# Graph layer and expert layer on 8 cores: another order of the last products, and loads split into two partition halves

**Profiler page.** One profiled execution on the slowest core, in us unless ns is written; L12 is line 12 of the kernel. 1 busy time (PEld: TensorE's weight loads), 2 busy tenths in 40 slices (PEclk: granted clock), 3 DMA queues, 4 the chain that ended last, 5 costly groups with the idle time before them and its releaser, 6 DMA issues.

```text
span 85.5 us, 1193 instructions; the slowest of 8 cores (83.4 to 85.5 us)
## 1 busy us (share of the span) xinstructions
PE 75.8 (89%) x367; PEld 56.0 (65%) x367; DVE 52.9 (62%) x191; ACT 45.6 (53%) x89; POOL 26.7 (31%) x33
## 2 busy tenths in 40 slices
PE   4995999969999999999999925999998899799970
PEld 1331444748778788887788805999993695676760
DVE  1243064997797997978979953024667688846250
ACT  6004004985995959939679690035314438497400
POOL 4040046056075290650925700326204217000000
PEclk9999999999999999999999999569999999999999
DMA  0879999999999999999999763000000000000011
GB/s 15 242 110 264 298 264 343 323 343 276 312 279 334 310 340 274 306 323 309 308 311 298 226 235 112 18 0 8 0 0 0 0 0 0 4 0 0 8 61 61
DMA packets 6898, 14.78 MB, mean 173 GB/s; under 512 B 1374, under 2 KB 2028, under 8 KB 6764
## 3 DMA queue, kind: packets, MB, share of 16 engines
q1 hardware_dynamic: 6892, 14.71, 57.0%
HBM read 14.45 MB, written 0.26 MB: 172 GB/s over the span
## 4 chain that ended last, share of the span: by engine, by line
PE 29%; SPq 26%; DMA 22%; DVE 11%; ACT 5%; issue 3%; POOL 1%
DMA adj_raw<-in_adj_dram 22%; SPq L301 8%; SPq L290 8%; SPq L298 5%; SPq L293 5%; PE banks L827 4%; PE banks L929 4%; PE banks L752 3%; PE banks L756 3%; PE banks L760 3%; DVE adj_lo L497 3%; PE banks L893 3%; PE banks L841 2%; ACT z_raw L408 2%; DVE work L515 2%
## 5 line engine op out<-in xcount | busy, mean ns | idle before, releaser
L752 PE MATMUL banks<-adj_hi,z_hi 128*128 128x512 f32 (+1 forms) x64 | 25.2, 393 | 3.5 <-DVE z_lo L545 2.7
L760 PE MATMUL banks<-adj_lo,z_hi 128*128 128x512 f32 (+1 forms) x64 | 24.2, 378 | 0.0
L402 ACT ACTIVATE adj_hi<-adj_raw 128x1024 fp32r<-128x1024 f32 (+1 forms) x16 | 15.1, 951 | 13.0 <-DMA adj_raw<-in_adj_dram 12.7
L756 PE MATMUL banks<-adj_hi,z_lo 128*128 128x512 f32 (+1 forms) x64 | 21.1, 375 | 0.0
L497 DVE TENSOR_TENSOR adj_lo<-adj_raw,adj_hi 128x1024 fp32r<-128x1024 f32 (+1 forms) x16 | 17.3, 1088 | 5.2 <-ACT adj_hi L402 5.1
L752 PEld LDWEIGHTS banks<-adj_hi,z_hi 128*128 128x128 f32 x64 | 12.8, 199 | 6.7 <-issue 3.4
L348 POOL TENSOR_TENSOR z_lo<-z_raw,z_hi 128x512 fp32r<-128x512 f32 x7 | 9.0, 1292 | 22.8 <-DVE z_hi L522 22.8
L343 POOL TENSOR_TENSOR rstd<-var,mhalf 128x4 f32<-128x4 f32 (+1 forms) x10 | 11.7, 1170 | 13.6 <-DVE var L534 13.4
L408 ACT ACTIVATE z_raw<-z_raw,shift,rstd 128x128 f32<-128x128 f32 x30 | 12.3, 481 | 5.0 <-DVE shift L540 5.0
L436 ACT ACTIVATE work<-banks,bcol 128x256 f32<-128x256 f32 x22 | 9.7, 472 | 9.4 <-PE banks L827 6.1
L760 PEld LDWEIGHTS banks<-adj_lo,z_hi 128*128 128x128 f32 x64 | 12.8, 200 | 2.3 <-DVE adj_lo L497 0.5
(11 more groups left out here) (84 smaller groups left out, 80.3 us busy)
## 6 DMA issues: line engine op xcount, KB each, us to landing
adj_raw<-in_adj_dram SPq DMA_DIRECT2D x12, 512.0 KB, 16.5
z_raw<-in_x_dram SPq DMA_DIRECT2D x16, 256.0 KB, 13.2
adj_raw<-in_adj_dram SPq DMA_DIRECT2D x8, 256.0 KB, 8.3
w_plain<-in_weights_dram SPq DMA_DIRECT2D x1, 1152.0 KB, 20.6
x_bias<-in_own_x_dram SPq DMA_DIRECT2D x1, 256.0 KB, 19.7
out_dram<-y SPq DMA_DIRECT2D x2, 128.0 KB, 1.7
cst<-in_consts_dram SPq DMA_DIRECT2D x1, 201.0 KB, 18.0
w_exp<-in_w_exp_dram SPq DMA_DIRECT2D x1, 128.0 KB, 17.7
```

Source lines behind the costliest of these rows:

```text
L402: nc.scalar.activation(adj_hi[:, (c - NATIVE) % SPLIT_RING, cols], adj_raw[:, c, cols], ACT.Copy).then_inc(adj_hi_ready, 1)
L752: return nc.tensor.matmul(dst, z_hi[:, v, CW * c + k, :], by_rows(adj_hi[:, (c - NATIVE) % SPLIT_RING], k)[:, cols], start=start, stop=False)
L756: return nc.tensor.matmul(dst, z_lo[:, v, CW * c + k, :], by_rows(adj_hi[:, (c - NATIVE) % SPLIT_RING], k)[:, cols], start=False, stop=stop)
L760: return nc.tensor.matmul(dst, z_hi[:, v, CW * c + k, :], by_rows(adj_lo[:, c], k)[:, cols], start=False, stop=stop)
```

**Timings so far.**

| what | value |
|---|---|
| median of 3 runs | 87.81 us (87.01 to 88.09) |
| the profiled execution's own time | 87.28 us |
| its span, slowest core | 85.5 us (cores: 83.4 to 85.5) |
| mean granted clock of TensorE by core | 0.98 on six cores, 1.00 on two |
| TensorE busy | 75.8 us (89%) |
| VectorE busy | 52.9 us (62%) |
| ScalarE busy | 45.6 us (53%) |
| GpSimd busy | 26.7 us (31%) |
| moved by DMA | 14.78 MB, mean 173 GB/s over the span |
| loads of 512 KB, issue to landing | 16.5 us |
| loads of x and x2, 256 KB, issue to landing | 13.2 us |

**Reference program.**

```python
def conv_branch(x, a, eps, W, b):           # twice: layernorm(x) and x2
    ax = a @ x                              # 4096 x 4096 by 4096 x 128
    h = ax + (1.0 + eps[0]) * ax
    for i in range(3):
        h = relu(h @ W[i].T + b[i])
    return h

merged = concatenate((out1, out2), axis=1) @ Wm.T + bm
x = x + merged
x = x + shared_mlp(layernorm(x)) + top2_gated_experts(layernorm(x))   # 4 experts
```

**Modification.** The tables of the tail get another order. The products of the last two chunks for the first half become two entries of the TensorE table: `last_half` 1 (x2), and later `last_half` 0 (x), with all four second-half products of x2 between them. Each product waits for the parts that it reads: those of x2 for the chunk's low part and x2's low part, those of x first for x's high part and then, for the four low-z products, for its low part. The four second-half products of x stay among the convolution layers. ScalarE's cast of the first expert weights (`first`) moves behind the first ReLU, and VectorE takes `partial` and `input` of the second half of x2 earlier.

Every load of x, x2 and adjacency is issued as two loads of 64 partitions. The upper 64 partitions take group `g ^ 1` where the lower take group `g`, of x, x2 and adjacency alike, so the sum over nodes stays complete. The semaphores of the loads are waited for at 32 instead of 16.

```diff
--- before.py
+++ after.py
@@ -24,6 +24,7 @@
 LAST = 2
 CUT = 4
 NATIVE = 2
+LANDED = 32
 WARM_UP = 17
 LN_EPS = 1e-5
 WROWS = 3 * NEXP + 2
@@ -57,10 +58,10 @@
 
 
 TENSOR_TAIL = (
-    (1, "last_chunks", 4), (1, "last_chunks", 5), (0, "conv", 1), (0, "conv", 0), (1, "last_chunks", 6),
-    (1, "last_chunks", 7), (0, "conv", 3), (0, "conv", 2), (1, "last_chunks", 0), (1, "last_chunks", 1),
-    (0, "conv", 5), (0, "conv", 4), (1, "last_chunks", 2), (1, "last_chunks", 3), (1, "conv", 1), (0, "merge", 0),
-    (1, "conv", 0), (1, "conv", 3), (1, "conv", 2), (1, "conv", 5), (1, "conv", 4), (0, "features", 0),
+    (0, "last_half", 1), (1, "last_chunks", 4), (1, "last_chunks", 5), (1, "last_chunks", 6), (1, "last_chunks", 7),
+    (0, "last_half", 0), (0, "conv", 1), (1, "last_chunks", 0), (0, "conv", 0), (0, "conv", 3), (1, "last_chunks", 1),
+    (0, "conv", 2), (0, "conv", 5), (1, "last_chunks", 2), (0, "conv", 4), (1, "last_chunks", 3), (1, "conv", 1),
+    (0, "merge", 0), (1, "conv", 0), (1, "conv", 3), (1, "conv", 2), (1, "conv", 5), (1, "conv", 4), (0, "features", 0),
     (1, "merge", 0), (0, "logits", 0), (0, "mlp", 0), (0, "mlp", 1), (0, "mlp", 2),
     (0, "mlp", 3), (0, "mlp", 4), (0, "mlp", 5), (1, "features", 0), (0, "mlp", 6), (1, "logits", 0), (1, "mlp", 0),
     (1, "mlp", 1), (0, "rows", 0), (1, "mlp", 2), (0, "mlp", 7), (1, "mlp", 3), (1, "mlp", 4),
@@ -68,14 +69,14 @@
     (1, "spread", 0), (0, "out", 2), (1, "out", 0), (1, "out", 1), (1, "out", 2),
 )
 SCALAR_TAIL = (
-    (0, "input", 0), (1, "partial", 0), (0, "first", 0), (0, "conv", 0), (0, "conv", 2), (0, "conv", 4), (1, "conv", 0),
+    (0, "input", 0), (1, "partial", 0), (0, "conv", 0), (0, "first", 0), (0, "conv", 2), (0, "conv", 4), (1, "conv", 0),
     (1, "conv", 2), (1, "conv", 4), (0, "sel", 0), (0, "features", 0), (0, "mlp", 0), (0, "mlp", 1), (0, "exp", 0),
     (0, "mlp", 2), (0, "mlp", 3), (0, "mlp", 4), (0, "exp", 1), (1, "features", 0), (0, "mlp", 5),
     (0, "mlp", 6), (1, "mlp", 0), (1, "mlp", 1), (1, "exp", 0), (0, "rows", 0), (1, "mlp", 2), (0, "mlp", 7),
     (1, "exp", 1), (1, "mlp", 3), (1, "mlp", 4), (1, "mlp", 5), (1, "mlp", 6), (1, "rows", 0), (1, "mlp", 7),
 )
 VECTOR_TAIL = (
-    (0, "input", 1), (0, "conv", 1), (1, "partial", 1), (0, "conv", 3), (1, "input", 1), (0, "conv", 5),
+    (0, "input", 1), (1, "partial", 1), (1, "input", 1), (0, "conv", 1), (0, "conv", 3), (0, "conv", 5),
     (1, "input", 0), (1, "conv", 1), (0, "merge", 0), (0, "moments", 0), (0, "aggregate", 0), (1, "conv", 3),
     (0, "normalise", 0), (1, "conv", 5), (0, "features", 0), (1, "merge", 0), (1, "moments", 0), (1, "aggregate", 0),
     (0, "logits", 0), (0, "max", 0), (0, "less", 0), (0, "sum", 0), (1, "normalise", 0), (0, "inverse", 0), (0, "compare", 0),
@@ -235,8 +236,19 @@
         rows_mm, rows_ready, spread_mm = of_halves("rows_mm"), of_halves("rows_ready"), of_halves("spread_mm")
         out_mm, out_ready = of_halves("out_mm"), of_halves("out_ready")
 
-        x_rows = x.rearrange("(b p t) f -> b p (t f)", p=P, t=T)
-        x2_rows = x2.rearrange("(b p t) f -> b p (t f)", p=P, t=T)
+        HALF_P = P // 2
+
+        def banded(src, g, upper, row, group, start, size):
+
+            return bass.AP(tensor=src.tensor, offset=src.offset + upper * HALF_P * row + (g ^ upper) * group + start,
+                           ap=[[row, HALF_P], [1, size]])
+
+        def node_rows(src, g, upper):
+            width = T * src.shape[1]
+            return banded(src, g, upper, width, P * width, 0, width)
+
+        def adj_rows(c, upper, start, size):
+            return banded(adj, c // CPG, upper, adj.shape[1], CPG * CCOLS, c % CPG * CCOLS + start, size)
 
         def x_slot(g):
             return z_raw[:, 0, node_group(g), :]
@@ -286,19 +298,25 @@
 
         @block.sync
         def _(sp):
+            halves_p = (slice(0, HALF_P), slice(HALF_P, P))
+
             def load_x(g):
-                sp.dma_start(x_slot(g), by_tile(x_rows[g])).then_inc(x_landed[g], 16)
+                for upper, parts in enumerate(halves_p):
+                    sp.dma_start(z_raw[parts, 0, node_group(g), :].rearrange("p t f -> p (t f)"), node_rows(x, g, upper)).then_inc(x_landed[g], 16)
 
             def load_x2(g):
-                sp.dma_start(x2_slot(g), by_tile(x2_rows[g])).then_inc(x2_landed[g], 16)
+                for upper, parts in enumerate(halves_p):
+                    sp.dma_start(z_raw[parts, 1, node_group(g), :].rearrange("p t f -> p (t f)"), node_rows(x2, g, upper)).then_inc(x2_landed[g], 16)
 
             def load_chunk(c):
                 if c < CUT:
                     for k, landed in enumerate((cut_landed[c], adj_landed[c])):
-                        sp.dma_start(adj_raw[:, c, k * ROWS:(k + 1) * ROWS],
-                                     adj[:, c * CCOLS + k * ROWS:c * CCOLS + (k + 1) * ROWS]).then_inc(landed, 16)
+                        for upper, parts in enumerate(halves_p):
+                            sp.dma_start(adj_raw[parts, c, k * ROWS:(k + 1) * ROWS], adj_rows(c, upper, k * ROWS, ROWS)
+                                         ).then_inc(landed, 16)
                     return
-                sp.dma_start(adj_raw[:, c, :], adj[:, c * CCOLS:(c + 1) * CCOLS]).then_inc(adj_landed[c], 16)
+                for upper, parts in enumerate(halves_p):
+                    sp.dma_start(adj_raw[parts, c, :], adj_rows(c, upper, 0, CCOLS)).then_inc(adj_landed[c], 16)
 
             load_x(0)
             load_x2(0)
@@ -393,9 +411,9 @@
             def split_chunk(c):
                 for k, cols in chunk_steps(c):
                     if c < CUT and k == 0:
-                        act.wait_ge(cut_landed[c], 16)
+                        act.wait_ge(cut_landed[c], LANDED)
                     else:
-                        act.wait_ge(adj_landed[c], 16)
+                        act.wait_ge(adj_landed[c], LANDED)
                     if c >= NATIVE + SPLIT_RING:
 
                         act.wait_ge(adj_used, c + 1 - NATIVE - SPLIT_RING)
@@ -518,11 +536,11 @@
                 last.then_inc(done_sem, 1)
 
             def split_x2(g):
-                dve.wait_ge(x2_landed[g], 16)
+                dve.wait_ge(x2_landed[g], LANDED)
                 nc.vector.tensor_copy(z_hi[:, 1, node_group(g), :], x2_slot(g)).then_inc(x2_hi_ready, 1)
 
             def x_moments(g):
-                dve.wait_ge(x_landed[g], 16)
+                dve.wait_ge(x_landed[g], LANDED)
                 bn_stats(g, x_slot(g).rearrange("p t f -> p (t f)"), range(T)).then_inc(ln_part, 1)
 
                 dve.wait_ge(ln_part, g + 1)
@@ -744,7 +762,7 @@
         @block.tensor
         def _(pe):
             def native(c, v, k):
-                pe.wait_ge(cut_landed[c] if k == 0 else adj_landed[c], 16)
+                pe.wait_ge(cut_landed[c] if k == 0 else adj_landed[c], LANDED)
                 return nc.tensor.matmul(agg[v], z_raw[:, v, CW * c + k, :], by_rows(adj_raw[:, c], k),
                                         start=c == 0 and k == 0, stop=False)
 
@@ -765,7 +783,7 @@
                 nc.tensor.matmul(banks[:, 7, :], idle[:, 0:P], idle[:], start=True, stop=True)
             everything = slice(0, ROWS)
 
-            pe.wait_ge(x2_landed[0], 16)
+            pe.wait_ge(x2_landed[0], LANDED)
             native(0, 1, 0)
             pe.wait_ge(z_dve_first, 1)
             native(0, 0, 0)
@@ -800,26 +818,42 @@
                     if k == CW - 1:
                         ins.then_inc(adj_used, 1)
 
-            def products(dst, c, v, k, cols, start, stop):
-                high(dst, c, v, k, cols, start)
-                low_z(dst, c, v, k, cols)
-                return low_adj(dst, c, v, k, cols, stop)
-
-            for c in range(CHUNKS - LAST, CHUNKS):
-                pe.wait_ge(*x2_lo_signal(c // CPG))
+            def last_nodes():
+                return [(c, k) for c in range(CHUNKS - LAST, CHUNKS) for k in range(CW)]
+
+            def split_ready(v, c):
                 pe.wait_ge(adj_lo_ready, ready(c))
-                pe.wait_ge(z_lo_ready, z_lo_count(c))
-                for v in (1, 0):
-                    for k in range(CW):
-                        ins = products(agg[v][:, halves[0].cols], c, v, k, halves[0].cols, False,
-                                       c == CHUNKS - 1 and k == CW - 1)
-                    if c == CHUNKS - 1:
-                        ins.then_inc(agg_done[v][0], 1)
+                if v == 1:
+                    pe.wait_ge(*x2_lo_signal(c // CPG))
+                else:
+                    pe.wait_ge(z_lo_ready, z_lo_count(c))
+
+            def last_half(part, v):
+                dst = agg[v][:, part.cols]
+                if v == 1:
+                    for c, k in last_nodes():
+                        split_ready(1, c)
+                        high(dst, c, 1, k, part.cols)
+                        low_z(dst, c, 1, k, part.cols)
```

(20 more changed lines are left out.)

**Forecast.** The prediction took TensorE to bound the kernel where the change acts. Its sum was 87.8 - 4.2 (idle time and slow clock) + 0.2 (convolution layers and cast) + 0.4 (doubled loads) = 84.2 us, range 82.2 to 86.4 us.

**Outcome.** Change in run time: +14.0%.

| | before | changed |
|---|---|---|
| median | 87.95 us (87.01 to 88.12, 4 runs) | 99.33 us (98.79 to 100.03, 4 runs) |
| ratio to before, 95% interval | | 1.140 (1.132 to 1.148) |
| span of the profiled execution, slowest core | 85.5 us | 98.1 us |

What follows compares the result with a forecast made beforehand.

Steps and rivals of the forecast that it cites:

- I charge 0.4 us: At the kernel's start, doubled half-size loads issue the first adjacency block about 1 us later; 0.4 us added to the time.
- They fill the gap: At the tail's start, 24 products of x2 (2.9 us) replace TensorE's idle 2.75 us while x's low part gets ready.
- 4.2 - 0.2 = 4.0 us: Tail: 4.2 us saved in idle time and slow clock, less 0.2 us for convolution latency and ScalarE's later weight cast.
- my 2.75 us of idle time: TensorE's idle stretch after the group ending at 49.6 us, waiting for x's last low part; predicted to vanish.
- Nothing for or against the second address range: Loads whose halves read two address ranges: 0 us charged, as the last landings have about a microsecond of slack.
- The way to the other side that I named: Early loads: doubled issues starve the queue, first two groups come 3 to 4 us late, 87.5 us; no separate chance.

**Why the prediction was wrong.**

I predicted 84.2 us, with 82.2 to 86.4 us as the range, and the kernel took 99.33 us. **The main cause is that every load was cut into two of 64 partitions each.** With the new order and whole loads the kernel took 86.60 us (0.996 of before); with loads cut into partition halves, whether they read one address range or two, 98.5 and 99.3 us (1.134 and 1.140). The form of 64 partitions is the larger part of it. With as many loads cut along the columns, so that each keeps 128 partitions, the kernel took 93.51 us (1.085), but its last full-width group of products ended only 2.0 us later than with whole loads, and the rest of its loss is mostly a wait of 6.48 us for the plain weights; with partition halves that same group ended 9.9 us later (its last four products start at 57.72 instead of 47.85 us). No run has column halves without the wait for the weights, so how the 14 points divide isn't settled further.

- **"I charge 0.4 us" for the doubled loads: this step failed, by a factor of about thirty.** The loads cost 14.4 points of 86 us, 12.4 us. I counted one late first block and took it that the rest had slack. That block was not late at all: TensorE began with it at 7.95 us, before at 8.37 us. Three other things were wrong. First, I took the issue time of a whole load for that of a half: 0.43 us; a load of 64 partitions took 0.60 us. Every 128 KB then needs 0.64 us of SyncE, which is 205 GB/s, and the trace has 204 and 197 GB/s between 8 and 24 us, against 309 before. Secondly, I held that what is back to back afterwards stays so. TensorE had been fed by a stream of 296 to 315 GB/s, and halves of 64 partitions moved at 257 GB/s even with the DMA engines full, so the last full-width group (the seventh of eight; I called it the sixth) ended 9.2 us later than before the change. Thirdly, I looked at the landings of the chunks alone and not at what is queued behind them: the weights were issued at 49.2 instead of 33.7 us, and TensorE stood idle for 4.90 us. That adds little to the price of the loads, though: with the wait for the weights moved behind these products in both kernels, the changed loads still cost 14.4 points (1.110 against 0.966), because the last chunk's low part itself was only ready at 61.3 us.
- **That the form itself is slow is shown by the run that kept number and size of the loads and changed only their shape** (512 KB, 64 partitions x 2048 elements): the rate fell from 317 to between 189 and 208 GB/s, and the kernel took 101.95 us, 1.19 times before. The Trainium skill has a rule for this in "SBUF — State Buffer", section "Door 1: The DMA port swizzle (why `[64,N]` ≈ `[32,N]`)": partitions 0 to 63 reach 8 of the 16 DMA ports of SBUF and 64 to 127 the other 8, with 196 GB/s measured for 64 partitions at 1 MiB and about 218 GB/s at best. By that rule a stream of such loads is slower than one of whole loads, and the trace agrees: 189 to 208 GB/s with a third of the bytes in whole loads, or about 157 to 178 GB/s for the 512 KB halves alone, an estimate that takes the whole loads at 317 GB/s, which is below those 196. The changed kernel's stream of halves of 128 and 256 KB moved at 256 to 260 GB/s, above those 218; in both places the measurement decides. That small neighbouring halves of both kinds are partly in flight together and so use both sets of ports would explain the higher rate, but no run here shows that.
- Two halves in place of a whole load never gained anything: 197 to 260 GB/s against 296 to 315 GB/s before. The Trainium skill, in "DMA: Bandwidth & Descriptors", section "Rules for kernel authors", says of two transfers to disjoint partition halves: "Don't bother — they serialize". The runs agree that it does not pay; whether the halves went one after the other they do not show.
- **"They fill the gap": wrong for the kernel as it was changed, right as a mechanism.** I checked the split of x2 and of the last chunks, and overlooked one more condition: the tail table stands behind the wait for the plain weights, and the last products of the first half had just been moved into it. Before the change, the weights had landed at 54.3 us, 2 us after those products began (issued at 33.7 us, 20.6 us to landing; both are in the trace of before). So the gap stayed, with the weights as its releaser (2.16 us with whole loads, 4.90 us with the changed ones), and so did the slow clock. With the wait moved to the first layer and whole loads, the kernel took 83.04 us, 0.966 of before (0.959 to 0.973): 2.9 us saved where I had put 4.2 - 0.2 = 4.0 us. TensorE was then busy for all 8 us from 48 to 56 us at full clock, and the first layer's matmul began 3.85 us earlier in its profile (53.65 us) than in that of before (57.50 us). That only 2.9 us of it reach the median fits the other cores: on that chip the cores of the kernel before spanned 82.2 us in the mean where the clock stayed at 1.00 and 84.0 us where it fell to 0.98, and all cores of the new one were at 1.00 and spanned 80.7 us. So a core gained 1.5 or 3.3 us; my 2.75 us of idle time was the gap of the slowest core alone, on another chip.
- **"Nothing for or against the second address range" held.** 1.140 with two ranges and 1.134 with one, with overlapping intervals.
- **The way to the other side that I named** (doubled issues starve the queue, the first groups come 3 to 4 us late) was real: x's high part of the second group came 4.1 us late. But I set the outcome at 87.5 us, as if that were all: the loss went on growing behind it, to 9.2 us at the end of the last group, and the weights added their wait. Nor was the gain of the order there to be set against it.

**What to carry to other kernels.**

If a load of this kind has to be cut, cut it along its columns and not into partition halves (1.085 against 1.134 here, and neither is free), and count the issues: bytes of one load divided by the time of one issue is a ceiling on the rate of the whole queue, and has to lie well above the rate that the compute lives on. When a block of work is moved, list every wait that stands ahead of its new place, also those written once above a table, and compare each with its landing time. When one queue issues everything in order, slower issues at the start delay first of all what is issued last.

**What the runs showed that I had not expected.**

- An issue of a load of 64 partitions took 0.60 us in the changed kernel (0.56 us the very first), one of 128 partitions 0.43 us where the queue was not full, whether it moved 256 KB or, cut along the columns, 128 KB. Half the partitions took longer to issue, not less. It is no fixed price: among the loads of 64 partitions with rows of 8 KB one issue took 0.47 us.
- A DMA share of about 1.0 says nothing of the rate: the engines were full at 315, 301, 257 and 197 GB/s, by the form of the loads.
- Keeping the bytes of a load and halving its partitions was worse (1.19, one run) than halving both (1.134).
